# VectorE's maximum and subtraction of a softmax step over 624 columns at once instead of in two halves

## The edit

The maximum and the subtraction are one instruction each over all 624 columns of a step (103 partitions), in place of two over 312. The maximum waits for both halves of the scores, the subtraction for the whole maximum; the counts of mx_ready and sd_ready follow. SV, sd and mx stay as they are, and so do TensorE's instructions.

```diff
@@ ScalarE
                     at_least(act, pn_ready, u)
-                    act.wait_ge(sd_ready, 2 * u + 2)
+                    act.wait_ge(sd_ready, u + 1)
                     nc.scalar.activation(pe_sb[:], sd[:], ACTF.Exp).then_inc(e_ready, 1)
@@ VectorE
-                for j in range(2):
-                    dve.wait_ge(sv_ps, 2 * s + j + 1)
-                    nc.vector.tensor_reduce(mx[:, regions(j), :], sv_scores[:, regions(j)], AX.X, ALU.max).then_inc(mx_ready, 1)
+                dve.wait_ge(sv_ps, 2 * s + 2)
+                nc.vector.tensor_reduce(mx[:], sv_scores, AX.X, ALU.max).then_inc(mx_ready, 1)
                 at_least(dve, e_ready, s)
-                for j in range(2):
-                    gs = regions(j)
-                    dve.wait_ge(mx_ready, 2 * s + j + 1)
-                    nc.vector.tensor_tensor(sd[:, gs], sv_scores[:, gs],
-                                            mx[:, gs, :, None].to_broadcast([KR, G // 2, H, F]),
-                                            ALU.subtract).then_inc(sd_ready, 1)
+                dve.wait_ge(mx_ready, s + 1)
+                nc.vector.tensor_tensor(sd[:], sv_scores, mx[:, :, :, None].to_broadcast([KR, G, H, F]),
+                                        ALU.subtract).then_inc(sd_ready, 1)
```

## The program it belongs to

```python
def _mhsa(x, Wq, Wk, Wv, Wr):
    B, n, D = x.shape                     # 2048, 39, 64
    q = (x @ Wq).reshape(B, n, HEADS, dh)
    k = (x @ Wk).reshape(B, n, HEADS, dh)
    v = (x @ Wv).reshape(B, n, HEADS, dh)
    scores = jnp.einsum('bihd,bjhd->bhij', q, k)
    attn = jax.nn.softmax(scores, axis=-1)
    out = jnp.einsum('bhij,bjhd->bihd', attn, v).reshape(B, n, D)
    return jax.nn.relu(out + x @ Wr)
...
embed_x = emb_table[X + offsets[None, :]]
att = embed_x
for i in range(LAYERS):                   # 3
    att = _mhsa(att, WQ[i], WK[i], WV[i], WR[i])
att_output = jax.nn.relu(att.reshape(B, FLAT) @ Wlin)
h = jax.nn.relu(embed_x.reshape(B, FLAT) @ W1 + b1)
h = jax.nn.relu(h @ W2 + b2)
dnn_output = jax.nn.relu(h @ W3 + b3)
return jax.nn.sigmoid(att_output + dnn_output)
```

## Where the time went without the edit

| | |
|---|---|
| time, median of 3 | 1980.72 us (1980.72 to 1986.18) |
| profiled execution | 1985.86 us, span 1983.9 us |
| TensorE matmuls busy | 1895.5 us, 96% |
| weight loads busy | 1674.4 us, 84% |
| chain of work that ended last | TensorE 87%, VectorE 2%, issue 1% |
| mean of one half: maximum, subtraction | 475 ns, 474 ns (768 of each) |
| VectorE busy | 1690.7 us, 85%, 3771 instructions |
| ScalarE busy | 1360.0 us, 69% |
| GpSimd busy | 893.6 us, 45% |
| granted TensorE clock | 0.995 |

### One profiled run, no edit

The page is one execution under the profiler, slowest core; times in us unless marked ns, Lnnn a source line. Parts: engine busy times, 40 slices in busy tenths (PEclk is TensorE's granted clock), DMA queues, the critical chain, the costliest instruction groups (busy, mean ns, idle before and its releaser), DMA issues.

```text
span 1983.9 us, 105327 instructions
## 1 busy us (share of the span) xinstructions
PE 1895.5 (96%) x44960; PEld 1674.4 (84%) x44960; DVE 1690.7 (85%) x3771; ACT 1360.0 (69%) x3993; POOL 893.6 (45%) x949
## 2 busy tenths in 40 slices
PE   1599999999999999999999999999999999999998
PEld 0488888888888888888888888888888888888887
DVE  3578989898898988889898898988889898888987
ACT  1476676767777777776767677677776767677675
POOL 6654454544445454454545445454454545444000
PEclk9999999999999999999999999999999999999998
DMA  3211111111111111111111111111111111111000
GB/s 111 69 29 31 32 29 33 28 32 30 30 33 29 32 29 31 31 28 34 27 33 29 31 32 29 32 30 30 31 30 33 27 33 29 31 31 26 21 19 18
DMA packets 67862, 64.73 MB, mean 33 GB/s; under 512 B 24056, under 2 KB 54792, under 8 KB 67400
## 3 DMA queue, kind: packets, MB, share of 16 engines
q1 hardware_dynamic: 47432, 37.52, 6.5%
q0 software_dynamic: 19968, 20.49, 5.3%
HBM read 27.24 MB, written 0.01 MB: 14 GB/s over the span
## 4 chain that ended last, share of the span: by engine, by line
PE 87%; DVE 2%; issue 1%; ACT 0%; POOL 0%; DMA 0%; POOLq 0%; ACTq 0%
PE SV L481 20%; PE Ob L498 14%; PE X L467 13%; PE X L460 9%; PE X L462 5%; PE X L461 5%; PE Mb L435 4%; PE Mb L436 3%; PE Mb L437 3%; PE Ob L460 3%; PE Ob L462 3%; PE Ob L461 3%; PE Ob L426 2%; PE Mb L453 1%; DVE pn L756 0%
## 5 line engine op out<-in xcount | busy, mean ns | idle before, releaser
L356 POOL DMA_INDIRECT emb<-L_rec_emb_table,idx_t x624 | 656.2, 1052 | 706.5 <-PE Ob L498 501.7
L751 DVE TENSOR_REDUCE den<-sd 103x16 f32<-103x624 f32 x384 | 308.3, 803 | 194.2 <-ACT sd L624 179.3
L481 PE MATMUL SV<-yv,xs 64*39 64x142 f32 x12288 | 453.8, 285 | 3.0 <-ACT v_sb L627 1.2
L481 PEld LDWEIGHTS SV<-yv,xs 64*39 64x39 f32 x12288 | 344.3, 112 | 55.5 <-issue 28.5
L731 DVE TENSOR_REDUCE mx<-SV 103x8 f32<-103x312 f32 x768 | 333.1, 475 | 22.8 <-PE SV L481 20.4
L608 ACT ACTIVATE xs<-Ob 128x312 f32<-128x312 f32 x256 | 110.4, 431 | 351.3 <-PE Ob L498 351.3
L498 PEld LDWEIGHTS Ob<-pt,v_sb 39*32 39x32 f32 x12288 | 273.0, 106 | 92.7 <-issue 91.1
L467 PE MATMUL X<-ident,pn 103*103 103x103 f32 x3072 | 343.6, 255 | 2.8 <-ACT yv L618 2.1
L467 PEld LDWEIGHTS X<-ident,pn 103*103 103x103 f32 x3072 | 322.2, 171 | 18.8 <-issue 9.2
L736 DVE TENSOR_TENSOR sd<-SV,mx 103x312 f32<-103x312 f32 x768 | 331.5, 474 | 0.1
L498 PE MATMUL Ob<-pt,v_sb 39*32 39x39 f32 x12288 | 324.5, 198 | 6.3 <-issue 5.5
(11 more groups left out here) (81 smaller groups left out, 2756.0 us busy)
## 6 DMA issues: line engine op xcount, KB each, us to landing
v_x<-v_sb SPq DMA_DIRECT2D x768, 39.0 KB
emb<-L_rec_emb_table,idx_t POOLq DMA_INDIRECT x624
xs<-L_rec_W SPq DMA_DIRECT2D x19, 256.0 KB
w<-L_rec_W SPq DMA_DIRECT2D x1, 512.0 KB
idx_in<-r_X SPq DMA_DIRECT2D x1, 312.0 KB, 3.9
b_b<-L_rec_b SPq DMA_DIRECT2D x1, 256.0 KB
b_b<-L_rec_b SPq DMA_DIRECT2D x1, 128.0 KB
w_b<-L_rec_W SPq DMA_DIRECT2D x1, 128.0 KB
```

The source lines that it names most:

```text
L356: nc.gpsimd.indirect_dma_start(out=emb[:, n % ER, f % 2 * D:(f % 2 + 1) * D], out_offset=None, in_=table, in_offset=bass.IndirectOffsetOnA ...
L481: last = nc.tensor.matmul(SV[64 * b:64 * b + F, at:at + YR], x_pair(u, e, p), yv[64 * e:64 * e + D, l, p, :], start=True, stop=True, skip_ ...
L751: nc.vector.tensor_reduce(den[:], pe_sb[:], AX.X, ALU.add).then_inc(den_ready, 1)
```

## A guess before measuring

The prediction took TensorE to bound the kernel, with 384 steps adding nothing on its path, perhaps 1 us where slack is short. From a base of 1980.72 us it forecast 1981.5 us, range 1975 to 1992.

## Measured

The kernel needs nearly the same time, 0.37% more.

The changed kernel took 1992.96 us (median of 16 runs, 1985.48 to 1996.31) against 1984.53 us (median of 16, 1980.24 to 1990.18). The ratio of the means is 1.0037, 95% interval 1.0025 to 1.0048: 0.37% slower, some 7 to 8 us.

What follows compares the result with a forecast made beforehand.

Steps and rivals of the forecast that it cites:

- TensorE sets the time, and the change matters only where TensorE waits: Whole kernel: TensorE busy 1895.5 us of 1983.9, 87% of the chain against VectorE's 2%; only moments TensorE waits for count.
- From the start of the maximum to the end of the subtraction 0.84 + 0.81 = 1.65 us, as long as the halves: VectorE, each step: subtraction starts 0.84 us after the whole maximum and takes 0.81; 1.65 us against the halves' 1.64.
- The maximum starts 0.1 to 0.2 us later in a step where it waited for the second half of the scores, and slack takes it up: VectorE's maximum: waiting for both score halves moves it 0.1 to 0.2 us; slack behind, 0.80 us before the exponential, covers it.
- 384 steps times nothing on the path, perhaps 1 us: Sum over all steps: no added time on the path, perhaps 1 us where slack is short.
- Slower if VectorE is held up by another operation and the later maximum delays the rest: Short-slack steps: later maximum delays exponential, value copies, then scores; 0.05 us in each of 384 steps gives 2000 us; slower 0.20.

## Looking back

### Why next to no change was forecast and 0.37% came

- **The main cause that the runs show.** One operation in place of two halves puts the subtraction directly behind the maximum whose result it needs. With halves, the second maximum runs between the first one and its subtraction, and the subtraction starts before the second maximum has ended. Now VectorE stands idle for 0.106 us in every step (40.7 us in all, 0.1 us before), and the way from the start of the maximum to the end of the subtraction grew from 1.64 to 1.72 us. Making the old halves wait for both maxima, with nothing else changed, made the way 1.85 us and the kernel 0.78% slower (0.62 to 0.95%). Giving the changed kernel its old way back (1.645 us), by taking out a separate wait that was always fulfilled, brought it from 0.37% to 0.14% slower.
- **"TensorE sets the time, and the change matters only where TensorE waits": right that most of it is absorbed, not right that only waits count.** 0.072 us in each of 384 steps would be 28 us if it lay on the path; the loss was 7 to 8. But in the pair of traces most of the difference lies in matmuls that wait for no semaphore (below).
- **"From the start of the maximum to the end of the subtraction 0.84 + 0.81 = 1.65 us, as long as the halves": the first term was too small.** It was taken from the pair of sum and reciprocal, between which stands only the wait that the reciprocal carries itself. Between maximum and subtraction stood another wait, for the exponential of the step before, as an instruction of its own. With halves it cost nothing; in the changed kernel it is exposed. The term measured 0.91 us, and 0.84 once that wait was gone.
- **"The maximum starts 0.1 to 0.2 us later in a step where it waited for the second half of the scores, and slack takes it up" (slack: time by which a result comes before it is needed): right.** The mean start moved by 0.074 us. With the maximum's late start alone, halves kept, the ratio was 0.9991 (0.9978 to 1.0003). The two steps of a tile that have no slack are those in which VectorE is late anyway by other work (the bias of the dense layer, the dense output), and there the scores are long finished when the maximum starts.
- **"384 steps times nothing on the path, perhaps 1 us": too small.** Slack was read in a step that has it (0.80 us ahead of the exponential). In step 4 of a tile the exponential starts 0.09 us behind the subtraction, and in step 19 TensorE loads its weights 0.05 to 0.06 us behind the operation of VectorE that follows the subtraction. These grew by 0.048 and 0.071 us, 1.9 us over 16 tiles. The other 5 us and more had no term in the sum.
- **"Slower if VectorE is held up by another operation and the later maximum delays the rest": the way to slower was named, with the wrong trigger.** Such steps are the ones in which TensorE waits; what is later there is the end of the subtraction through the longer way, not the start of the maximum.
- **What the prediction had not in view: the weighted sum** (TensorE's product of attention weights and values). It took 7.5 us more in the trace after, in steps with packets of GpSimd's row gathers around it. Without the gathers of tiles 1 to 15 those matmuls took 206.5 us with halves and 207.0 with whole operations, and the two kernels differed by 2.5 us (1946.42 and 1948.95) in place of some 8. That gathers are needed for this part of the loss is likely and not shown: the interval of that ratio is plus or minus 0.3%, and there is one trace of each. Why matmuls that wait for no semaphore pause beside gather packets, and why more so when VectorE's way is longer, stays open.
- **What also stays open: the part that goes with whole operations as such.** The changed kernel with its way restored is still 0.14% slower than before (0.01 to 0.27%), and 0.2% slower than the halves with the late start alone (1987.55 and 1983.13 us), whose way and lateness are the same as its own. Nothing in the prediction priced this, and no run takes it apart.

The Trainium skill, on the page "VectorE: DVE Perf Modes", section "Rules for kernel authors", advises for chained operations "Minimize op *count*, not sems". For this pair of dependent operations the case shows a limit of that advice: 768 operations fewer took 3.1 us off VectorE's busy time and yet made the kernel slower, and one fulfilled wait fewer gave 0.07 us a step back. The page "Perfetto Trace Analysis" of the Trainium skill, section "Optimizing Scalar/DVE Operations", says that where VectorE is not saturated but causes bubbles on other engines, breaking up instructions may let work end sooner. The trace agrees in that VectorE is 85% busy and the halves end 0.07 us sooner; but without the separate wait the whole operations end as soon (1.645 against 1.647 us).

### What to carry to other kernels

Splitting a pair of dependent operations into halves lets the second half's work stand between the first half's result and its use; merging them saves little time when operations already overlap, and it exposes every wait between the two. Before the merged length is taken from a pair nearby, count the wait instructions between the two operations: one that is always fulfilled still takes time there. Look for the price first in the steps in which the engine is late by other work, not in the average step. Where two variants have the same waits and lengths and still differ in time, as here by 0.2%, say that the account is not complete.

### What the runs showed of the hardware that was not expected

- Between the maximum of 624 columns and the subtraction that needs its result, a separate wait that is always fulfilled took 0.07 us: 0.91 us from start to start with it, 0.84 without.
- Operations of VectorE without such a need overlap: two maxima of 312 columns, 0.475 us each, took 0.86 us together, and the next operation started 0.78 us after the first. One maximum of 624 columns took 0.805 us: of the 0.145 us by which two halves taken alone exceed it, 0.09 were already hidden by the overlap.
- GpSimd's gather instructions took 1192 ns each with whole operations on VectorE (744.0 us in all) and 1052 ns with halves (656.2 us), though no gather was changed. The changed kernel without the separate wait shows 734 us, and the three kernels with halves and other waits 665 to 688 us, so this goes with the form of VectorE's operations and not with the time lost; the cause was not looked for.
- Without the gathers of 15 tiles the kernel is 1.85% faster, though TensorE's instructions are the same. In the pair of traces 20.4 us of it lie ahead of step 24 and 24.5 us between steps 24 and 382, of these 23.8 in the weighted sum, which pauses for about 0.8 us in step 4 of nearly every tile when gathers run, and never in that step without them.
